# Query, key and value weights loaded first, and the keys' and values' product in two halves

## What was changed

SyncE issues the query weights alone, and the key and value weights behind them, when the first of the experts' weights has landed; the rest of the old 768 KB load comes where the key and value weights were. On GpSimd the first batch's value copy and the splitting of the bias stand before the experts' loads, and the inverse root of the norm "M" stands before the last load. The product of a batch's keys and values becomes two products of 256 columns, each with its own bias product: batch 0's keys stand between the turning of its first attention and the turning back, ahead of batch 1's last second passes, and its values ahead of the gate. The bias goes through sc0 instead of sc1 and the two batches' banks are swapped. The lists of ScalarE, VectorE and TensorE are reordered around this, and at the second attention and the end. The inverse roots of the norms get a semaphore of their own for the steps that VectorE does. No arithmetic is added but the second halves' instructions.

```diff
         out_last, turned_last, f_last = (up[0], up[1]), (gen[1], sc[0]), (sc[1], sc[3])
         first_banks, third_banks = (up[0], sc[2]), (up[1], sc[3])
-        kv_banks = (sc[0], sc[1])
+        kv_banks = (sc[1], sc[0])
         value_banks = ((gen[0], gen[0]), (gen[1], sc[2]))
         second_banks = ((sc[0], sc[1], up[0], up[1]), (sc[2], sc[3], sc[0], sc[1]))
 
@@ -262,6 +262,8 @@
...
@@ -298,10 +300,11 @@
             sp.wait_ge(ctx_loaded[1], 16)
             sp.dma_start(small[:, :, :], io["small"]).then_inc(small_in, 16)
             sp.dma_start(ebias[:, :], io["e_b"].to_broadcast([128, E])).then_inc(small_in, 16)
-            sp.wait_ge(w1_cast, 16)
-            sp.dma_start(qof[:, :, :, :], io["qof"]).then_inc(qof_in, 16)
+            sp.wait_ge(w3_cast, 16)
+            sp.dma_start(qof[:, 0, :, :], io["qof"][:, 0, :, :]).then_inc(q_in, 16)
+            sp.dma_start(kvw[:, :, :], io["kvw"]).then_inc(kv_in, 16)
             sp.wait_ge(pv0, nth(pv0, 0))
-            sp.dma_start(kvw[:, :, :], io["kvw"]).then_inc(kv_in, 16)
+            sp.dma_start(qof[:, 1:3, :, :], io["qof"][:, 1:3, :, :]).then_inc(qof_in, 16)
             sp.dma_start(sw2[:, :], io["sw2"]).then_inc(sw2_in, 16)
             sp.wait_ge(w2_cast, 16)
             load_rows(Q_B, ROWS, rows_in)
...
             def root(s, b):
-                pool.wait_ge(ln_eps[s], nth(ln_eps[s], b, 1))
+                pool.wait_ge(ln_eps_dve[s], 1)
                 pool.wait_ge(halves, 1)
                 P.tensor_tensor(rstd[s][b][:, :], ve[s][b][:, :], minus_half[:, :], ALU.pow)\
...
 
             def sum_query_weights():
-                pool.wait_ge(qof_in, 16)
-                pool.wait_ge(nm0, nth(nm0, 1))
+                pool.wait_ge(q_in, 16)
+                pool.wait_ge(nm0, nth(nm0, 1, 2))
                 P.tensor_tensor(q_sum[:, :], qof[:, 0, 0, :], qof[:, 0, 1, :], ALU.add).then_inc(q_summed, 1)
 
+            shares()
             exponent()
-            shares()
             zeros()
             identity()
+            key_weights()
             root('P', 0)
-            key_weights()
+            values(0)
+            split_bias()
             load_cast(w3, 'w3', w3_cast)
-            rsqrt('P', 1)
-            values(0)
             load_cast(w1, 'w1', w1_cast)
             values(1)
-            split_bias()
+            rsqrt('P', 1)
             sum_query_weights()
+            root('M', 0)
             load_cast(w2, 'w2', w2_cast)
-            root('M', 0)
             rms_k(0)
             rsqrt('M', 1)
             rms_k(1)
@@ -457,8 +460,8 @@
             add_f_bias_last()
             rsqrt('Q', 1)
             rms_q(1)
+            rsqrt('F', 0)
             add_f_bias(0)
-            rsqrt('F', 0)
             root('F', 1)
...
             def keep_bias():
                 act.wait_ge(bias_out, 1)
-                copy(kv_bias[:, :], sc[1][:, :]).then_inc(bias_kept, 1)
+                copy(kv_bias[:, :], sc[0][:, :]).then_inc(bias_kept, 1)
...
@@ -603,55 +606,55 @@
             exp_first(1, 0, 1)
             exp_first(1, 0, 2)
             exp_first(1, 0, 3)
+            keep_bias()
             max0_rows(1, 1)
             exp_first(1, 1, 2)
             exp_first(1, 1, 3)
             exp_first(1, 1, 1)
+            raw_first(1, 0)
+            turned(x2nT, x2nT_out, x2nT_kept, 0)
             exp_first(1, 1, 0)
-            turned(x2nT, x2nT_out, x2nT_kept, 0)
-            raw_first(1, 0)
+            exp_gate(0)
             keep_norm(0)
-            exp_gate(0)
-            keep_bias()
+            squares_keys(0)
             raw_first(1, 1)
             tanh_experts(0, 0)
-            squares_keys(0)
-            tanh_experts(0, 1)
             keep_values(0)
             scale_keys(0)
+            tanh_experts(0, 1)
+            tanh_shared(0)
+            pair_second_keys(0, 0, 0)
+            pair_second_keys(0, 0, 1)
+            pair_second_keys(0, 1, 0)
+            keep_hidden(0, 0)
+            turned(x2nT, x2nT_out, x2nT_kept, 1)
+            keep_norm(1)
+            keep_values(1)
+            exp_gate(1)
             squares_keys(1)
-            turned(x2nT, x2nT_out, x2nT_kept, 1)
...
             max1_rows(0, 0)
             squares(q_tok, square_q, ssq_q, q_taken, q_ssq, 1)
             exp_second(0, 0)
+            exp_second(0, 1)
+            max1_rows(0, 1)
             turned(qT, qT_out, qT_kept, 1, D)
-            max1_rows(0, 1)
-            exp_second(0, 1)
             exp_second(0, 2)
...
             def add_eps(s, b):
                 dve.wait_ge(ln_var[s], nth(ln_var[s], b, 1))
                 V.tensor_scalar(ve[s][b][:, :], mv[s][b][:, 1:2], EPS_LN, float(HD) if s == "P" else 1.0,
-                                ALU.add, ALU.mult).then_inc(ln_eps[s], 1)
+                                ALU.add, ALU.mult).then_inc(ln_eps_dve[s], 1)
...
             ln_moments('M', x1_done, nth(x1_done, 0), 0)
             add_eps('M', 0)
             ln_apply('M', 0)
-            center_queries()
             gate(0)
             divide_first(1)
+            center_queries()
+            add_first(1)
             silu(0, 0)
-            add_first(1)
             ln_moments('M', x1_done, nth(x1_done, 1), 1)
             hidden(0, 0)
             ln_apply('M', 1)
             silu(0, 1)
+            shared_hidden(0)
             hidden(0, 1)
-            shared_hidden(0)
             gate(1)
             add_experts(0)
             ln_moments('Q', x2_done, nth(x2_done, 0), 0)
@@ -937,8 +940,8 @@
             q_bias(0)
             hidden(1, 1)
             shared_hidden(1)
+            scale_queries(0)
             center_last()
-            scale_queries(0)
...
             divide_second(1, 0)
             divide_second(1, 1)
             add_last(0)
+            add_both_last(0)
             add_second_last(0)
+            add_second_last(1)
             moments_last(0)
-            add_second_last(1)
             moments_last(1)
             join_last()
             add_eps('F', 1)
-            add_both_last(0)
             add_both_last(1)
             add_outer_last(0)
             add_outer_last(1)
@@ -1006,23 +1009,29 @@
             def turn_bias():
                 pe.wait_ge(bias_parts, 4)
                 pe.wait_ge(consts_made, 2)
-                pe.wait_ge(exp0, nth_exp(1, 0, 1))
+                pe.wait_ge(exp0, nth_exp(1, 0, 0))
                 for f in range(4):
-                    last = mm(sc[1][:, f * 128:(f + 1) * 128], kv_parts[:, f, :], ident_b[:, :], start=True, stop=True)
+                    last = mm(sc[0][:, f * 128:(f + 1) * 128], kv_parts[:, f, :], ident_b[:, :], start=True, stop=True)
                 last.then_inc(bias_out, 1)
 
-            def keys_values(b):
+            def project(b, first, last):
+                for c in range(C):
+                    mm(kv_banks[b][:, first:last], ctxT[b][:, c, :], kvw[:, c, first:last], start=c == 0, stop=False)
+                pe.wait_ge(bias_kept, 1)
+                pe.wait_ge(share_set, 1)
+                return mm(kv_banks[b][:, first:last], share[:, :], kv_bias[:, first:last], start=False, stop=True)
+
+            def keys(b):
                 pe.wait_ge(ctxT_kept, nth(ctxT_kept, b, 1))
                 pe.wait_ge(kv_in, 16)
 
-                pe.wait_ge(*(summed(1, 0, 1) if b else summed(1, 1, 0)))
-                if b == 0:
+                pe.wait_ge(*(summed(1, 1, 0) if b else summed(1, 0, 1)))
+                if b == 1:
                     pe.wait_ge(qw_made, 1)
-                for c in range(C):
-                    mm(kv_banks[b][:, :], ctxT[b][:, c, :], kvw[:, c, :], start=c == 0, stop=False)
-                pe.wait_ge(bias_kept, 1)
-                pe.wait_ge(share_set, 1)
-                mm(kv_banks[b][:, :], share[:, :], kv_bias[:, :], start=False, stop=True).then_inc(kv_out, 1)
+                project(b, 0, D)
+
+            def last_values(b):
+                project(b, D, 2 * D).then_inc(kv_out, 1)
 
             def turn_keys(b):
                 pe.wait_ge(k_scaled_done, nth(k_scaled_done, b, 1))
@@ -1086,6 +1095,8 @@
             def again_scores(b, j, *groups):
                 for g in groups:
                     wait_free(again_free[b][j][g])
+                    if (b, j, g) == (1, 1, 0):
+                        pe.wait_ge(bias_kept, 1)
                 pe.wait_ge(q_paired, nth(q_paired, b, 2))
                 for i in range(C):
                     for g in groups:
@@ -1336,8 +1347,8 @@
             turn_context(1)
             score_pair(0, 1, 0)
             score_pair(0, 1, 1)
+            again_scores(0, 0, 0, 1)
             score_pair(0, 1, 2)
-            again_scores(0, 0, 0, 1)
             turn_max_first(0, 0)
             again_scores(0, 0, 2, 3)
             again_max(0, 0)
@@ -1349,46 +1360,48 @@
             turn_max_first(0, 1)
             score_pair(1, 0, 2)
             again_max(0, 1)
+            score_pair(1, 0, 3)
             again_scores(1, 0, 0, 1)
```

(68 more changed lines are left out.)

## What the kernel has to compute

```python
def _layernorm(x, axis=-1): ...
def _L0_xattn_ref(q, k, v):                     # 8 heads, of 16 rows each
    qh = q.reshape(b * h, d // h, m)
    kh = k.reshape(b * h, d // h, -1)
    vh = v.reshape(b * h, c // h, -1)
    scale = 1.0 / jnp.sqrt(jnp.asarray(d // h, dtype=q.dtype))
    qk = jnp.einsum('bdm,bdn->bmn', qh, kh) * scale
    sm = jax.nn.softmax(qk, axis=-1)
    return jnp.einsum('bmn,bcn->bcm', sm, vh).reshape(b, c, m)
# _L0_ffn_ref: 8 experts of 128, top 2 by sigmoid(x @ gate.T) + bias, each
#     (silu(xb @ w1e.T) * (xb @ w3e.T)) @ w2e.T in bf16, plus a shared expert
# _L1_xattn_ref: q = rms_norm(linear(x, q_w, q_b), norm_q_w)       16 heads of 16
#     k_img, v_img from the first 128 context rows; the text part of the context is empty
#     out = linear(softmax(q k_img / 4) v_img, o_w, o_b)
# _L1_ffn_ref: x @ (weight * scale_weight[:, None]).T + bias
x = x + _L0_xattn_ref(_layernorm(x), ctx_2048, ctx_2048)
x = x + _L0_ffn_ref(_layernorm(x), ...)
x = x + _L1_xattn_ref(_layernorm(x), ctx_2048, ...)
x = x + _L1_ffn_ref(_layernorm(x), ...)
```

## The kernel as it stood

| | before |
|---|---|
| median of 3 runs | 72.62 us (72.29 to 72.63) |
| the profiled execution | 72.72 us, span of its slowest core 71.0 us |
| spans of the 8 cores | 69.6 to 71.0 us |
| busy, share of the span: TensorE, VectorE, ScalarE, GpSimd | 90%, 71%, 55%, 28% |
| granted clock of TensorE | 9 or more tenths in every slice |
| bytes moved | 4.75 MB in DMA packets |
| weights of queries, outputs, last layer | 768 KB, 6.2 us from issue to landing |
| weights of keys and values | 512 KB, 6.3 us |
| weights of the experts | 3 x 512 KB, 8.3 us |

### Profiler output for the unedited kernel

How to read it: one execution, slowest core, us unless ns; L and a number is a source line. 1 busy time by engine, 2 the same in 40 slices (tenths; PEclk the granted TensorE clock), 3 DMA queues, 4 the chain that set the end, 5 groups by cost and what they waited for, 6 DMA issues and landing times. The chain is left out here.

```text
span 71.0 us, 1903 instructions; the slowest of 8 cores (69.6 to 71.0 us)
## 1 busy us (share of the span) xinstructions
PE 63.8 (90%) x700; PEld 42.8 (60%) x700; DVE 50.6 (71%) x151; ACT 39.0 (55%) x106; POOL 19.5 (28%) x52
## 2 busy tenths in 40 slices
PE   4999999999999945999999979899989999899840
PEld 1343569666748523754577838575769778577630
DVE  4763998957549512785998799959971899488860
ACT  3567415939239293744699989843287406701200
POOL 6453970000000091000821079607440000080030
PEclk9999999999999999999999999999999999999999
DMA  0741508995059934927100000000000000000202
GB/s 0 221 36 61 153 4 155 180 159 102 2 62 321 326 113 37 215 49 259 51 0 0 0 0 0 0 5 0 0 9 0 0 0 9 0 0 0 74 0 74
DMA packets 2456, 4.75 MB, mean 67 GB/s; under 512 B 528, under 2 KB 1552, under 8 KB 2448
## 3 DMA queue, kind: packets, MB, share of 16 engines
q1 hardware_dynamic: 1728, 2.96, 14.5%
q0 software_dynamic: 432, 1.57, 13.4%
q10 hardware_dynamic: 288, 0.11, 0.5%
HBM read 5.95 MB, written 0.26 MB: 88 GB/s over the span
## 5 line engine op out<-in xcount | busy, mean ns | idle before, releaser
L732 DVE TENSOR_REDUCE nmax<-sc 128x2 f32<-128x512 f32 x8 | 5.2, 686 | 1.6 <-PE sc L1076 1.6
L998 PE MATMUL up<-idle 128*128 128x512 bf16 (+1 forms) x13 | 5.3, 556 | 1.0 <-DVE idle L697 1.0
L540 ACT ACTIVATE probs<-sc 128x512 f32<-128x512 f32 x9 | 4.9, 602 | 1.6 <-PE sc L1101 1.6
L1092 PE MATMUL sc<-q_pair,xc 32*128 32x256 f32 x36 | 5.4, 389 | 0.0
L824 DVE TENSOR_REDUCE nmax<-sc 128x4 f32<-128x512 f32 x6 | 3.8, 686 | 1.9 <-PE sc L1233 1.9
L432 POOL TENSOR_TENSOR q_sum<-qof 128x256 f32<-128x256 f32 x1 | 0.7, 725 | 14.5 <-DMA qof<-in_qof 14.5
L1076 PE MATMUL sc<-k_pair,xnP 32*128 32x512 f32 x16 | 4.6, 695 | 0.0
L1121 PE MATMUL gen<-probs,val 128*32 128x128 f32 x128 | 4.3, 276 | 0.0
L1092 PEld LDWEIGHTS sc<-q_pair,xc 32*128 32x128 f32 x36 | 3.5, 184 | 0.9 <-issue 0.2
L732 DVE TENSOR_REDUCE nmax<-up 128x2 f32<-128x512 f32 x5 | 3.2, 680 | 0.9 <-PE up L1076 0.9
L1121 PEld LDWEIGHTS gen<-probs,val 128*32 128x32 f32 x128 | 3.3, 109 | 1.0 <-issue 0.9
(11 more groups left out here) (224 smaller groups left out, 177.8 us busy)
## 6 DMA issues: line engine op xcount, KB each, us to landing
w<-in_w POOLq DMA_DIRECT2D x3, 512.0 KB, 8.3
qof<-in_qof SPq DMA_DIRECT2D x1, 768.0 KB, 6.2
xc<-in_xc SPq DMA_DIRECT2D x4, 128.0 KB, 3.4
kvw<-in_kvw SPq DMA_DIRECT2D x1, 512.0 KB, 6.3
rows<-in_rows SPq DMA_DIRECT2D x1, 512.0 KB, 3.7
small<-in_small SPq DMA_DIRECT2D x1, 264.0 KB, 2.9
sw<-in_sw SPq DMA_DIRECT2D x1, 128.0 KB, 6.3
out_y<-probs SPq DMA_DIRECT2D x1, 128.0 KB, 1.7
```

The costliest lines, as they stand in the source:

```text
L540: nc.scalar.activation(probs0[b][:, PAIR * g:PAIR * g + PAIR, :, j * 128:(j + 1) * 128], again_banks[b][j][g][:, :].rearrange("n (p i m) - ...
L732: V.tensor_reduce(nmax0[b][:, j, PAIR * g:PAIR * g + PAIR], score_banks[b][j][g][:, :].rearrange("m (p n) -> m p n", p=PAIR), AX.X, ALU.ma ...
L998: mm(out[:, 0:columns], idle[:, :].to_broadcast([128, 128]), idle[:, :].to_broadcast([128, columns]), start=True, stop=True)
L1092: mm(again_banks[b][j][g][:, :].rearrange("n (p i m) -> n p i m", p=PAIR, i=C)[:, :, i, :], pair_rows(xc[b][:, 1, :], g)[:, i * 128:(i + 1 ...
```

## Forecast, written ahead of the run

TensorE and VectorE were taken to alternate as the limit up to the second attention; VectorE's terms (-1.1 + 0.4 + 0.4 + 0.4) came to about nothing, and some 0.3 us of TensorE's 0.9 counted, giving 72.3 us, range 71.3 to 73.4.

## Timing with the edit

Run time went down by 1.5%.

| | before | changed |
|---|---|---|
| median | 72.53 us (4 runs, 72.29 to 72.63) | 71.28 us (4 runs, 71.15 to 71.89) |
| ratio | | 0.985, 95% interval 0.981 to 0.989 |
| second chip, later | 72.33 us (13 runs) | 71.35 us; ratio 0.985, 0.981 to 0.990 |
| profiled execution, its slowest core | 72.72 us, span 71.0 | 71.15 us, span 69.4 |
| spans of the 8 cores, median | 70.1 us | 69.05 us |

The change is faster by 1.5%, about 1.1 us. In some executions of most kernels here, that of before included, one core alone ran some 2 us longer than the rest; the ratios leave these out and the medians do not, but with batch 0's product put back all four executions were so, and its time and ratio contain them.

The account below looks back on a forecast made before the run.

Parts of the forecast that it names:

- the root on GpSimd: Handover from first attention to experts: with query weights in early, batch 0's inverse root starts about 1.1 us sooner.
- The keys' half in idle time: Half of batch 0's product, about 0.95 us, goes into time in which TensorE was idle or would wait.
- The wait for the bias copy: Keys' bias product waits for ScalarE's copy behind four exponentials, until 23.6: first batch's turned attention 0.4 us later.
- The values ahead of the gate: Values' half stands ahead of the gate's product; a ScalarE copy hides about half, leaving a 0.4 us price.
- The centring of the query weights: On VectorE, 0.69 us moves from a 1.43 us wait into a stretch almost without gaps; 0.4 us counted.
- The reordered additions at the end: At the kernel's end, the new order of additions was counted as gaining nothing.
- the sum on VectorE's chain: Up to the second attention: -1.1 + 0.4 + 0.4 + 0.4, about nothing for VectorE.
- small TensorE term: TensorE has about 0.9 us less to do later; some 0.3 us taken as gained up to the second attention.
- the likeliest case: Whole kernel: the predicted time of 72.3 us.

## Afterwards

### Why the prediction was right or wrong

**What caused the gain.** In the kernel before, batch 0's product of keys and values (1.93 us of TensorE from its first pass to the next work) stood between the turning of batch 1's first attention and its turning back, where batch 1's chain waited behind it. The change does it earlier as two halves: the keys between the turning of batch 0's attention and its turning back, and the values ahead of the gate. Batch 1's second score passes, which had stood before batch 0's turning back, move behind it. With the halves put back in the changed kernel, it took 75.81 us, and TensorE waited 1.23 and 0.63 us where they had been: 1.86 us of holes for 1.94 us of product. From the turning of batch 1's first maxima to its turning back the median core takes 12.45 us instead of 13.47, and what follows is about as long as before (35.36 against 35.28). The product's new place alone, on the new loads, gave 0.1 us (72.21 against 72.33), and the other ingredient alone, the subtraction of batch 1's first maxima ahead of its last two score products, nothing (72.46 against 72.45); both together gave 1.2%. The new order of the later part, behind the turning back, adds some 0.3 us by the traces; the whole times do not resolve it. The subtraction starts ScalarE's exponentials about 0.7 us sooner, and without it TensorE waited 0.64 us for the first of them before the small products that turn the bias. Not separated is what the moved score passes give by themselves, which take 0.97 us in their new place against 1.72. They are not the whole cause, since they stand in the new place also in the kernel with the halves put back, where the same stretch took 14.15 us.

**The largest term, the root on GpSimd (-1.1 us), was the step that failed.** The prediction read from the rows that GpSimd's sum of the query weights, landed late, delays the root and lets TensorE wait 1.71 us. The rows were true of the slowest core. On the other seven cores of the same execution the sum started between 22.96 and 23.93 us, the root was ready in time, and TensorE waited 0.65 us. With the loads and GpSimd's order changed and the product left in place the kernel took 72.65 us against 72.55, and with the root alone moved ahead of the sum that stretch from batch 1's maxima to its turning back grew by 0.32 us. The term was worth about nothing. It is still a real path: the changed kernel with the root held back to 26.3 us took 72.67 us and lost all of its gain.

**The keys' half in idle time, right, and sized too small.** It was put at about 0.95 us of product in time that TensorE had free, and 0.3 us of TensorE's saving was counted as gained, for VectorE was taken as the other limit. About 1.0 us was gained, as both halves found room and not only the keys'. VectorE had room: in that stretch it was busy for 8.3 of 13.5 us before and for 7.5 of 12.4 after.

**The wait for the bias copy (+0.4 us) did not come about as a cost.** The copy was put at 23.6 us, by exponentials that end where they ended before. In the changed kernel it ended at 23.02 on the slowest core, and the turning back of batch 0 came at 23.32 where it had been at 23.34; on the median core it came 0.52 us earlier (22.85 against 23.37), as it no longer stands behind batch 1's second score passes. Where the exponentials do start as late as before, with only the subtraction of the maxima put back behind the two score products, the price appears about as forecast: 0.64 us of waiting, a copy that ends at 23.45 on the median core, and a turning back of batch 0 0.35 us later, counted from batch 1's maxima, than in the kernel before. The prediction did not see that one swapped pair in the diff decides this.

**The values ahead of the gate (+0.4 us).** From the pass for the normalised rows to the gate's product the median core took 1.07 us before and 1.25 after: 0.2 us, half of the estimate. The mean product of the query weights, about 0.5 us, had stood there before, and its leaving was not counted.

**The centring of the query weights (+0.4 us).** It stands at 31.19 on the slowest core, ends at 31.87, and VectorE's next step, for which it would have waited on the turning back of 31.32 in any case, starts at 31.80. It cost nothing that a trace shows.

**The reordered additions at the end (0 us)** were judged rightly: from batch 1's turning back to the last output's first addition 35.28 us before and 35.36 after. By the traces the new order of that part even saves 0.3 us, which pays back most of what the product's new place costs there (35.66 with the old order).

So the sum on VectorE's chain came out near zero by a term that was not there (-1.1) and prices of which only some 0.2 of 1.2 us was paid. That these two errors nearly cancelled, and left the forecast near its small TensorE term, was luck. The time, 71.28, lies at the very edge of the range (71.3 at its low end), 1.0 us under the likeliest case. The direction rested on the right mechanism, the size on the rows of one unusual core.

### What to carry to other kernels

Before a wait of the slowest core is made the main term, look at the same wait on the other cores: what one core suffers by a late landing need not be a price of the kernel. Work that stands between two steps of a chain is moved with profit into holes found earlier, but only if all that it needs is there by then, so look in a diff for the small swaps that bring its inputs forward; tested one by one, such parts can each seem worth nothing. Work moved forward also brings its load onto the path: in a second profile of the changed kernel the key and value weights landed late on three of eight cores, and TensorE waited 0.46 to 1.23 us for them, so such a move wants its load issued with room to spare.

### What the runs showed of the hardware

- GpSimd and VectorE slowed each other. With the sum of the query weights (GpSimd, 0.71 us, two inputs in SBUF) running while VectorE normalised, VectorE's 128x256 instruction took 0.81 us on all eight cores; with GpSimd idle or issuing a transfer it took 0.41. The Trainium skill, page "SBUF — State Buffer", section "Who interferes with whom", says that a VectorE instruction in a two-port mode and a GpSimd instruction contend for one shared pair of ports, and that the one that comes second is blocked fully. The trace agrees that they contend. The delay was 0.40 us where the two overlapped for 0.65 (25.92 to 26.57), so a full block of the second is not what the spans show; spans on GpSimd are rough.
- The same load took different times on the cores of one execution, from issue to landing: the 768 KB of query, output and last weights 4.1 to 6.2 us in the kernel before, the 512 KB of key and value weights 5.4 to 7.8 us in the changed kernel's second profile.
- Cutting a float32 product of 512 columns into two of 256, with twice as many weight loads, cost nothing: 1.93 us from the first pass of the whole one to the next work (31.08 to 33.01), 0.97 for a half (26.53 to 27.50). In the whole one the weight loads had gaps of 0.24 us that the halves do not have.
